# Layer 0 of all batches first, at 512 columns, through a DRAM scratch; then layers 1 to 3 with deeper rings

### What is the reference?

```python
# layer 0: base product, plus a two-of-eight gated low-rank part
logits = x @ Wr.T + 5 * one_hot(lang_id)
gates  = softmax of the two largest logits, placed at their experts
x = x + x @ W0.T + 2 * sum_e gates[e] * (x @ A0[e].T) @ B0[e].T
# layer 1: a matrix that differs per batch by a 0/1 mask
x = x + x @ W1.T + b1 + coeff[b] * (x @ (2 * mask[b] - 1))
# layer 2: a full 1024 x 1024 matrix picked by the batch's id
x = x + x @ W2[id[b]].T
# layer 3: rank 16, picked by the same id
x = x + (x @ B3[id[b]].T) @ A3[id[b]].T
```

### What does the change do?

Stage one does layer 0 of all batches, two batches at a time: the 256 tokens of each lie side by side, so that base and low-rank up products have 512 columns and fill a PSUM bank. Each result tile is split in high and low, staged in a ring of two and stored to a DRAM scratch x1 (16.8 MB in all, in runs of 1 KB). Stage two reads x1 back, one batch of 2 MB at a time into two buffers, and streams layer 1 of batch t+1 interleaved with layer 2 of batch t, with a raw ring of 8 and split rings of 4; layer 3 follows each batch. SBUF of stage one is reused by stage two under new names (W1 where the high part of W0 lay, the raw ring where its low part lay). The loops over batches are unrolled. The low-rank down products and the transposes keep their shapes and number. The diff, cut to its core:

```diff
+def tile_order():
+    order = [(1, 0, i) for i in range(OT)]
+    for t in range(BATCHES):
+        if t + 1 < BATCHES:
+            order += [(1, t + 1, 0), (1, t + 1, 1), (1, t + 1, 2)]
+            for i in range(5):
+                order += [(2, t, i), (1, t + 1, i + 3)]
+            order += [(2, t, 5), (2, t, 6), (2, t, 7)]
+        else:
+            order += [(2, t, i) for i in range(OT)]
+    return order
+TILES = tile_order()
+PLACE = {tile: q for q, tile in enumerate(TILES)}
+L1_TILES_TO = [sum(x[0] == 1 for x in TILES[:q + 1]) for q in range(len(TILES))]
+AFTER_L2 = {PLACE[2, t, OT - 1] + 1: t for t in range(BATCHES - 1)}
+def l1_bank(t, i):
+    return 4 + (PAIRS * t + i // 2) % 3
+def l2_bank(t, i):
+    return ([4, 5, 0, 1] if t == BATCHES - 1 else [0, 1, 2, 3])[i // 2]
 def cond_resid_kernel(nc, x, lang_ids, coeff, ids, mask, w0, wr, a0, b0, w1, bias1, w2, a3, b3, out):
+    x1 = nc.dram_tensor("x1", [BATCHES, P, 2, KT, TOKENS], F32, kind="Internal").ap()
     ctx = ExitStack()
     with ctx:
+        top = [1152]
...
+        at_w0_hi, at_w0_lo = region(32 * KB), region(32 * KB)
+        at_in0 = [region(32 * KB), region(32 * KB)]
+        at_raw_x = region(16 * KB)
+        at_lora = region(17 * KB)
+        at_in1 = region(16 * KB)
+        w0_hi = placed(at_w0_hi, "w0_hi", [P, OT, KT, P], F32R)
...
+        w0_lo = placed(at_w0_lo, "w0_lo", [P, OT, KT, P], F32R)
+        in0 = [placed(at_in0[s], f"in0_{s}", [P, 2, KT, COLS], F32R) for s in range(2)]
+        w0_raw = placed(at_in0[1], "w0_raw", [P, OT, KT, P], F32)
+        raw_x = placed(at_raw_x, "raw_x", [P, QUARTERS, 2 * COLS], F32)
+        awr = placed(at_lora, "awr", [P, KT, 2, HL], F32R)
+        b0_hi = placed(at_lora + 8704, "b0_hi", [P, D], F32R)
+        b0_lo = placed(at_lora + 8704 + 4096, "b0_lo", [P, D], F32R)
+        a0_raw = placed(at_in1, "a0_raw", [P, KT, P], F32)
+        b0_raw = placed(at_in1 + 4096, "b0_raw", [P, D], F32)
+        wr_raw = placed(at_in1 + 8192, "wr_raw", [P, KT, EXPERTS], F32)
+        x1_stage = sb("x1_stage", [P, 2, 2, COLS], F32R)
         gated = sb("gated", [P, TT, ER])
-        gatedT_hi = sb("gatedT_hi", [P, TOKENS], F32R)
-        gatedT_lo = sb("gatedT_lo", [P, TOKENS], F32R)
+        gatedT_hi = sb("gatedT_hi", [P, COLS], F32R)
...
+        raw = placed(at_w0_lo, "raw", [P, RAW_RING, KT, P], F32)
+        hi_ring = placed(at_in0[0], "hi_ring", [P, RING, KT, P], F32R)
+        lo_ring = placed(at_in0[0] + 16 * KB, "lo_ring", [P, RING, KT, P], F32R)
+        in1 = [placed((at_in1, at_lora)[s], f"in1_{s}", [P, 2, KT, TOKENS], F32R) for s in range(2)]
+        in2 = [placed(at_in0[1] + s * 16 * KB, f"in2_{s}", [P, 2, KT, TOKENS], F32R) for s in range(2)]
+        in3 = placed(at_raw_x, "in3", [P, 2, KT, TOKENS], F32R)
...
+            def store_x1(n, i):
+                g = OT * n + i
+                sp.wait_ge(x1_lo_ready, g + 1)
+                for b in range(2):
+                    sp.dma_start(x1[2 * n + b, :, :, i, :],
+                                 x1_stage[:, g % 2, :, b * TOKENS:(b + 1) * TOKENS].bitcast(F32)).then_inc(x1_stored[g % 2], 16)
...
+            def load_in1(t):
+                if t < 2:
+                    for s in range(2):
+                        sp.wait_ge(x1_stored[s], 32 * OT // 2)
+                if t == 0:
+                    sp.wait_ge(awr_lo_ready, 1)
+                    sp.wait_ge(b0_lo_ready, 1)
+                elif t == 1:
+                    sp.wait_ge(l0_done, OT * DUOS)
                 else:
-                    sp.wait_ge(lo_ready, 16 * tt + before + 1)
-            def load_raw(slot, src, dtype=F32):
-                dst = raw[:, slot, :, :].rearrange("p k c -> p (k c)")
-                sp.dma_start(dst if dtype == F32 else dst.bitcast(dtype), src).then_inc(raw_landed[slot], 16)
-            def load_x(batch, half, slot):
...
+            def load_tile(q, expert):
+                layer, t, i = TILES[q]
+                slot = q % RAW_RING
+                if q < RAW_RING:
+                    sp.wait_ge(l0_done, OT * (DUOS - 1) + q + 1)
+                    sp.dma_start(w1_full[:, q, :, :].rearrange(flat), w1[q]).then_inc(w1_landed[q], 16)
                 else:
-                    load_raw(slot, w2[bass.ds(expert, 1), c, :, :].rearrange("e p c -> (e p) c"))
+                    sp.wait_ge(lo_ready, q - RAW_RING + 1)
...
+            for n in range(DUOS):
+                if n + 1 < DUOS:
+                    for c in range(QUARTERS):
+                        load_x(n + 1, c)
+                for i in range(OT):
+                    store_x1(n, i)
+                    if n == 1 and i == 0:
+                        load_in1(0)
+                    if n == DUOS - 1 and i >= 1:
+                        load_tile(i - 1, None)
+            load_tile(OT - 1, None)
+            load_in1(1)
...
+            def free_bank(n, i):
+                g = OT * n + i
+                if g >= 4:
+                    pe.wait_ge(x1_lo_ready, g - 3)
...
+            def base0_high(n, i):
+                free_bank(n, i)
+                if i == 0:
+                    pe.wait_ge(x_lo_ready, QUARTERS * (n + 1))
+                if n == 0:
+                    pe.wait_ge(w0_hi_ready, i + 1)
+                for k in range(KT):
+                    product(bank[i % 4], [(w0_hi[:, i, k, :], in0[n % 2][:, 0, k, :]),
+                                          (w0_hi[:, i, k, :], in0[n % 2][:, 1, k, :])], k == 0, False)
+            def base0_low(n, i):
+                if n == 0:
+                    pe.wait_ge(w0_lo_ready, i + 1)
...
+            def up0(n, i):
                 cols = slice(i * P, (i + 1) * P)
-                product(half_of(L0_BANK[i // 2], i),
-                        [(b0_hi[:, cols], gatedT_hi[:, :]), (b0_hi[:, cols], gatedT_lo[:, :]),
-                         (b0_lo[:, cols], gatedT_hi[:, :])], False, True, l0_done)
-            def streamed(t, q, banks, in_hi, in_lo, in_ready):
...
+            def streamed(q, o, halves):
+                slot, i = q % RING, TILES[q][2]
+                pe.wait_ge(hi_ready, q + 1)
+                for k in range(KT):
+                    product(o, [(hi_ring[:, slot, k, :], halves[:, 0, k, :]), (hi_ring[:, slot, k, :], halves[:, 1, k, :])],
+                            i % 2 == 0 and k == 0, False)
+                pe.wait_ge(lo_ready, q + 1)
+                product(o, [(lo_ring[:, slot, k, :], halves[:, 0, k, :]) for k in range(KT)], False, True, tile_done)
+            def layer1(q, t, i):
...
             base0(0, 1)
-            pe.wait_ge(awr_lo_ready, 1)
-            down_projections(0)
-            for i in range(2, 5):
-                base0(0, i)
-            turn_gated(0)
-            base0(0, 5)
-            pe.wait_ge(b0_lo_ready, 1)
-            pe.wait_ge(gatedT_lo_ready, 1)
-            for i in range(6):
+            down(0)
+            base0(0, 2)
+            base0_high(0, 3)
+            turn(0)
+            base0_low(0, 3)
+            for i in range(4):
...
+            for n in range(DUOS):
+                for i in range(4 if n == 0 else 0, OT):
+                    base0(n, i)
+                    up0(n, i)
+                    if i == 4 and n + 1 < DUOS:
+                        down(n + 1)
+                if n + 1 < DUOS:
+                    turn(n + 1)
+            for q, (layer, t, i) in enumerate(TILES):
+                if layer == 1:
+                    layer1(q, t, i)
+                else:
+                    layer2(q, t, i)
+                if q in AFTER_L2:
+                    layer3_rank(AFTER_L2[q])
+                if q - 1 in AFTER_L2:
+                    layer3_up(AFTER_L2[q - 1])
+            layer3_rank(BATCHES - 1)
+            layer3_up(BATCHES - 1)
...
+            def evacuate0(n, i):
+                g = OT * n + i
+                act.wait_ge(l0_done, g + 1)
+                if g >= 2:
+                    act.wait_ge(x1_stored[g % 2], 32 * (g // 2))
+                act.activation(x1_stage[:, g % 2, 0, :], bank[i % 4], ACT.Copy).then_inc(x1_hi_ready, 1)
...
+            def evacuate0(n, i):
+                g = OT * n + i
+                dve.wait_ge(x1_hi_ready, g + 1)
+                dve.tensor_tensor(x1_stage[:, g % 2, 1, :], bank[i % 4], x1_stage[:, g % 2, 0, :].bitcast(F32),
+                                  ALU.subtract).then_inc(x1_lo_ready, 1)
...
+            def split_tile(q):
+                if q + 1 < len(TILES):
+                    finish(q + 1)
+                dve.wait_ge(hi_ready, q + 1)
+                if q >= RING:
+                    dve.wait_ge(tile_done, q - RING + 1)
+                dve.tensor_tensor(lo_ring[:, q % RING, :, :].rearrange(flat), raw[:, q % RAW_RING, :, :].rearrange(flat),
+                                  hi_ring[:, q % RING, :, :].bitcast(F32).rearrange(flat),
+                                  ALU.subtract).then_inc(lo_ready, 1)
```

More of the change, by code:

```diff
@@ L44 @@
 TOKENS = 256
+DUOS = BATCHES // 2
+COLS = 2 * TOKENS
 D = 1024
@@ L70 @@
```

(315 more changed lines are left out.)

622 lines of the change are left out of this document (164 added, 458 removed).

### Where does the old version spend its time?

How to read it: one execution, slowest core, us unless ns; L and a number is a source line. 1 busy time by engine, 2 the same in 40 slices (tenths; PEclk the granted TensorE clock), 3 DMA queues, 4 the chain that set the end, 5 groups by cost and what they waited for, 6 DMA issues and landing times.

```text
span 646.2 us, 13709 instructions
## 1 busy us (share of the span) xinstructions
PE 637.2 (99%) x5288; PEld 635.4 (98%) x5288; DVE 400.0 (62%) x668; ACT 331.6 (51%) x442; POOL 5.5 (1%) x15
## 2 busy tenths in 40 slices
PE   8999999999999999999999999999999999999996
PEld 7999999999999999999999999999999999999995
DVE  4879545775367752768427674386653875548772
ACT  4676325754167532774327734277343764337652
POOL 1100000000000000000000000000000000000000
PEclk9999999999999999999999999999999999999999
DMA  7976323563235523455214652337423473305811
GB/s 267 410 265 199 130 68 116 161 233 106 97 102 183 198 97 97 130 186 200 94 69 153 197 184 79 97 130 236 150 65 97 158 257 100 98 34 179 279 62 66
DMA packets 31225, 97.37 MB, mean 151 GB/s; under 512 B 4578, under 2 KB 5602, under 8 KB 31202
## 3 DMA queue, kind: packets, MB, share of 16 engines
q1 hardware_dynamic: 26882, 89.19, 41.0%
q10 hardware_dynamic: 4320, 7.87, 3.4%
HBM read 88.65 MB, written 8.39 MB: 150 GB/s over the span
## 4 chain that ended last, share of the span: by engine, by line
PE 97%; DMA 1%; ACT 0%; POOL 0%; SPq 0%; issue 0%; DVE 0%; ACTq 0%
PE sums L332 97%; DMA raw<-in_w 1%; PE sums L394 0%; POOL raw L325 0%; ACT stage L737 0%; ACT w_hi L567 0%; SPq L258 0%; DVE rank_rows L910 0%; ACT rank_rows L616 0%; SPq L227 0%; ACTq L739 0%
## 5 line engine op out<-in xcount | busy, mean ns | idle before, releaser
L332 PE MATMUL sums<-in_hi,hi_ring 128*128 128x256 f32 x1024 | 252.7, 284 | 0.0
L332 PE MATMUL sums<-in_lo,hi_ring 128*128 128x256 f32 x1024 | 251.8, 283 | 0.0
L785 DVE TENSOR_TENSOR lo_ring<-raw,hi_ring 128x1024 fp32r<-128x1024 f32 x128 | 156.6, 1223 | 99.8 <-ACT hi_ring L567 99.6
L567 ACT ACTIVATE hi_ring<-raw 128x1024 fp32r<-128x1024 f32 x128 | 135.4, 1057 | 140.0 <-PE sums L332 120.4
L332 PEld LDWEIGHTS sums<-in_lo,hi_ring 128*128 128x128 f32 x1024 | 196.5, 192 | 0.0
L332 PEld LDWEIGHTS sums<-in_hi,hi_ring 128*128 128x128 f32 x1024 | 196.4, 192 | 0.0
L332 PE MATMUL sums<-in_hi,lo_ring 128*128 128x256 f32 x1024 | 146.4, 283 | 0.0
L332 PEld LDWEIGHTS sums<-in_hi,lo_ring 128*128 128x128 f32 x1024 | 133.2, 192 | 0.1
L332 PE MATMUL sums<-in_hi,w_hi 128*128 128x256 f32 x512 | 125.3, 284 | 1.1 <-ACT w_hi L567 0.7
L332 PE MATMUL sums<-in_lo,w_hi 128*128 128x256 f32 x512 | 125.1, 283 | 0.2 <-DVE in_lo L986 0.2
L760 DVE TENSOR_TENSOR raw<-raw,w_full 128x1024 f32<-128x1024 f32 x64 | 78.2, 1222 | 36.1 <-ACT raw L545 35.9
(11 more groups left out here) (86 smaller groups left out, 431.4 us busy)
## 6 DMA issues: line engine op xcount, KB each, us to landing
raw<-in_w SPq DMA_DIRECT2D x72, 512.0 KB, 3.5
raw<-in_mask SPq DMA_DIRECT2D x64, 512.0 KB, 3.3
out<-stage ACTq DMA_DIRECT2D x30, 256.0 KB, 4.0
raw<-in_x SPq DMA_DIRECT2D x14, 512.0 KB, 3.3
w_full<-in_w SPq DMA_DIRECT2D x8, 512.0 KB, 9.4
a_raw<-in_a SPq DMA_DIRECT2D x48, 64.0 KB, 3.5
w_full<-in_x SPq DMA_DIRECT2D x2, 512.0 KB, 5.1
w_full<-in_a SPq DMA_DIRECT2D x1, 512.0 KB, 8.1
```

The source lines that it names most:

```text
L332: mm = pe.matmul(o, w, v, start=first and n == 0, stop=last and n == len(parts) - 1, skip_group_check=True)
L567: act.activation(dst, raw[:, slot_of(j), :, :], ACT.Copy).then_inc(hi_ready, 1)
L785: dve.tensor_tensor(lo.rearrange(flat), raw[:, slot_of(j), :, :].rearrange(flat), hi.bitcast(F32).rearrange(flat), ALU.subtract).then_inc( ...
```

### What were the times without the change?

| | before |
|---|---|
| median of 3 runs | 647.44 us (647.03 to 648.17) |
| profiled execution, span | 646.2 us |
| TensorE busy | 637.2 us (99%), 5288 matmuls |
| VectorE busy | 400.0 us (62%) |
| ScalarE busy | 331.6 us (51%) |
| DMA | 97.37 MB, mean 151 GB/s |
| mean granted TensorE clock | 0.998 of full speed |

### What did the forecast say?

The prediction took TensorE to set the end. From 647.4 us it subtracted 17 us for wider matmuls and added 3 us for start, waits and scratch traffic, giving 633.5 us as printed, range 626 to 642.

### Faster or slower?

The edit saved 0.76% of the run time.

The changed kernel takes 642.66 us (median of 4 runs, 642.2 to 643.3) against 647.78 us before in the same comparison: a ratio of 0.9924, 95% interval 0.991 to 0.9938. It is 5.1 us faster, or 4.0 to 5.8 us by the interval. The forecast was 633.5 us with a range of 626 to 642, so the direction was right and the time lies just outside the range.

The account below looks back on a forecast made before the run.

Parts of the forecast that it names:

- 220 ns for a 512-column matmul, 17 us in sum: Stage one, layer 0: each of 864 wide matmuls takes 220 ns against 240 ns for two narrow ones, saving 17 us.
- a floor that wide matmuls leave behind: TensorE: something per matmul, guessed the weight load, sets a floor near 120 ns; 512 columns are far above it.
- 1 to 2 us for short waits and the scratch traffic together: Short waits for rings and bank releases, plus scratch traffic of 16.8 MB each way, cost 1 to 2 us in sum.
- about 1 us on the start: Start of stage one: the first tile needs 2 MB of x instead of 1 MB, costing about 1 us.
- The pace of stage two: Stage two: looks safe, as the last batches already ran layers 1 and 2 without layer 0, TensorE busy 38.00 of 38 us.
- The strongest way to a slower kernel: Stage two: ScalarE and VectorE miss a tile per 2.9 us; TensorE waits 3 us per batch, near 656 us; slower 0.06.

### Why the forecast had the direction right and the size wrong

**What decides the time: the width, at 13.1 ns a pair.** Layer 0's 1728 matmuls of 256 columns became 864 of 512. A 256-column matmul takes 120.0 ns, a 512-column one 226.9 ns (216 in a row in 49.01 us), so each wide one saves 13.1 ns against two narrow ones. The gain is 864 x 13.1 ns = 11.3 us. Once the down products of the second pair of batches were asked for two tiles later, which removes a pause of TensorE, the kernel took 637.77 us; with only the width undone in that kernel it took 648.33 us, against 647.39 us before the change. The width is the whole gain.

**The step that failed first: 220 ns for a 512-column matmul, 17 us in sum.** The forecast saw that 256 columns at 2.4 GHz leave 13 ns of a 120 ns step uncovered, gave 213 to 227 ns for 512 columns as bounds, by whether these 13 ns vanish or stay, and took 220 between them. The measured 226.9 ns is the upper bound: the extra 256 columns cost 226.9 - 120.0 = 106.9 ns, which is 256 columns at 2.4 GHz (106.7 ns), so the uncovered 13 ns are there at both widths. The forecast had read the low-rank down products, which alternate 272 and 136 columns at 0.24 us a pair, as a sign that the 13 ns belong to a floor that wide matmuls leave behind. There may be a floor for the narrow one: 408 columns at 0.417 ns and twice 13.3 ns would be 197 ns, and the 64 down products of a pair of batches took 7.58 us, or 237 ns for each two. But such a floor doesn't bear on the steps of 256 and 512 columns, which both are columns and 13 ns. What the 13 ns are was not tested. The term was mis-sized by 17 - 11.3 = 5.7 us.

The Trainium skill, page "TensorE: Matmul & The Clock Gate", section "Back-to-back issue gap", gives N/2.4 + 2.5 ns as the gap of isolated matmuls; worked out for 512 columns, that is an estimate of 215.8 ns. The trace differs, with 226.9 ns, and the measurement decides: the slope per column agrees, the fixed part is 13 ns here, in a stream where every matmul has its own weight load.

**The second step that failed: 1 to 2 us for short waits and the scratch traffic together.** There was one wait of 3.1 us for the x of the second pair of batches, and the lower clock after it made it some 4.8 us. This x could be split only when W0's raw tiles had left its buffer at 41 us, and ScalarE then stood 3.07 us at a staged tile whose slot was waiting for a scratch store to land, with two of the four quarters of x queued behind it. TensorE asked for x at 48.1 us and got it at 51.2 us. With the down products asked for two tiles later the kernel took 637.77 us, 4.9 us less than the changed kernel's 642.66 us; with four staging slots instead of two it took 638.06 us and the pause 0.6 us.

**What the clock added.** The granted clock was 1.00 in the rows of the pause, 0.63 in the mean of the 1.76 us after it, 0.50 (1.2 GHz) from 53 to 55 us and 0.97 in the 2 us behind, some 3.4 us at the lower level in all. The 145 matmuls after the pause took 27.87 us. With the pause partly filled by 16 useless transposes the clock stayed at 1.00, the same 145 took 26.23 us, 1.6 us less, and the kernel took 640.47 us, 2.2 us less. The Trainium skill, page "TensorE: Matmul & The Clock Gate", Part 1, states that the clock of an idle TensorE falls back to 1.2 GHz and that activity releases it. The rows 1.00, 0.63, 0.50, 0.97 agree, with the fall showing only once work had begun again.

**What held, or cost less.** The forecast put about 1 us on the start, where twice as much of x must land before the first tile. The chains of the kernel before and of the changed one have the second output tile begin at 11.50 and 14.16 us:

```profile
11.50 15.54 PE sums L332 x128
```

```profile
14.16 22.41 PE sums L325 x128
```

By then 24 wide matmuls were done, 14.16 - 24 x 0.227 = 8.7 us without useful work, against 11.50 - 24 x 0.12 = 8.6 us before: the start cost 0.1 us more. The pace of stage two held. It was argued from the last batches of the kernel before, which ran without layer 0 between the tiles, and the 3084 matmuls of stage two took 120.0 ns each, with the scratch read back beside them. The strongest way to a slower kernel, ScalarE and VectorE too slow for a stretch without layer 0, didn't come: in the densest of the windows read, 263 to 370 us, VectorE was busy 88.22 of 107 us and TensorE all of it:

```profile
263.00:370.00 107.00, 107.00 (x892) 107.00 (x893) 88.22 (x115) 78.06 (x101) 0.00 (x0) 1.00 0.79 278
```

The only large wait of TensorE that the scratch traffic explains is the one behind that store in ScalarE's order.

**The sum.** 11.3 us from the width, less 3.1 us of pause, less 1.7 us of clock, leaves 6.5 us; the profiled spans differ by 5.8 us and the medians by 5.1 us. The remaining 0.7 to 1.4 us was not traced; about 0.9 us is what the kernel with the width undone lost against the kernel before. The forecast had 17 us less 3 us for start, waits and scratch traffic, which is 14 us (its printed terms add up to 633.4 us, not 633.5): of the 9 us that it missed by, 5.7 us is the width, some 2 us the pause with its clock, and the rest the untraced part.

### What carries over to other kernels?

Price a wider matmul from the trace: subtract the columns at the granted clock from the measured step, keep the rest as a fixed cost on each matmul, as it stayed here from 256 to 512 columns, and count how many matmuls vanish. Then walk the in-order queues once over the first round of a new ring: a wait for a store ahead of work that TensorE needs soon holds up both. Here asking later took away 4.9 us and two more slots 4.6 us. When TensorE must wait anyway, count what the clock may take after it as well.

### What did the runs show of the hardware?

A matmul of the fp32r streams of one width took its columns at 2.4 GHz and 13 ns more, 120.0 ns at 256 columns and 226.9 ns at 512; the stream that alternates 272 and 136 columns took longer than that, 237 ns for each two where 197 ns would follow. A pause of 3.1 us was followed by about 3.4 us at the lower clock, while pauses of 1.6 us and 0.6 us at the same place were followed by 1.00. Sixteen transposes that nobody reads, put into the 3.1 us pause, made the kernel 2.2 us faster.
